# A two-layer decoder in one launch: half the projections in the rotary attention, queries of the recurrence on another engine, and 23 unread products on TensorE

## The chip, the cores and the metric

The kernel runs on one core of a Trainium2 chip, in one launch. The time is the device time of that launch in microseconds; three runs of the kernel before gave 2126.2, 2126.6 and 2127.64 us, median 2126.6 us. Engines are named as in the profile: PE is TensorE (PEld its weight loads), DVE is VectorE, ACT is ScalarE, POOL is GpSimd, SP is SyncE, which here only issues DMAs.

## What is computed

The input x is 64 sequences of 64 tokens with 128 features. Six sublayers are added to it in turn. The change touches the first two:

```python
# 1. attention, 16 heads of 8 features, causal, rotary positions
q = (x @ wq + bq).reshape(B, S, 16, 8);  k = (x @ wk + bk).reshape(B, S, 16, 8)
rot_even = x_even * cos - x_odd * sin          # for q and for k
rot_odd  = x_even * sin + x_odd * cos
x = x + softmax(q @ k.T / sqrt(8) + causal) @ v @ wo + bo

# 2. recurrence (mLSTM in its parallel form), 4 heads of 32 features; k = v = the context
log_fg = log_sigmoid(fg);  cs = cumsum(log_fg)
log_D  = cs - cs.T + ig.T  (below the diagonal);  D = exp(log_D - max)
C = (q @ k.T / sqrt(32)) * D
h = (C / (max(|sum C|, exp(-max)) + eps)) @ v
x = x + (h - mean(h)) * rsqrt(var(h) + 1e-5) * scale
```

Then follow a mixture of experts, a second attention (no rotary positions, slopes instead), a cross attention and a layer of soft experts.

## The kernel before

The 4096 tokens are 32 tiles of 128 tokens (two sequences each). x stays on chip as `xs` (tokens on partitions) and, normalised and transposed, as `xnT` (features on partitions). Each sublayer is one block: every engine has its own program, a loop of turns written out in full, and semaphores join them. In turn t an engine works on several tiles at once, each at another step (tile t+4 is projected while tile t is transposed), so the order within a turn is the order of the source. At a block's start SP issues the loads of its constants; the engines wait for all of them (`consts_in`).

**Attention** (`attention(..., layer)`, both layers). In a turn PE does: probabilities times values (L376), transposes of the probabilities (L387), the output projection (L398), the projections of queries and keys (L408), of values (L419), a transpose of the inverse sums (L429), a transpose of the next sublayer's normalised x (L283), and the scores (L444 for mask and slopes, L448). In layer 0 there are four projections instead of two: `wq`, `wk` and the same with neighbouring columns swapped, `wqs`, `wks`, since a rotary turn needs each feature and its partner on the same partition. DVE adds the bias and multiplies by cosine or sine (L510, four instructions into `terms`), and POOL adds the two halves to `qT` (L537) and `kT` (L541), spreads the keys by head (`kblk`, L548) and takes the reciprocal root of the norm (L264, L266). DVE's turn otherwise is: two row maxima (L469, L470), a subtraction (L474), sums (L480), reciprocals and their copy `inv` (L484, L486), the update of x (L493, L500), its statistics (L245, L250) and the normalisation (L273). ACT does the exponentials and copies out of PSUM.

**Recurrence** (`mlstm`). First a chain for the gates of all tiles at once: products with the gate weights (L687, L690), transposes (L695), DVE (L781, L786), two ACT functions with a table load between them (L890, L892), DVE (L789), a product for the running sum (L699), DVE, a transpose (L701), a running minimum on DVE (L798), a transpose (L703). Meanwhile POOL separates the queries by head for the first two tiles (`q2`, L860) and writes the selector `sel` (L864). Then 32 turns: PE adds mask, selector and query products into `p_x` (L746, L749, L756), multiplies by the values (L721) and projects the values (L734); ACT takes the exponential (L902), copies the values (L913) and squares (L922); DVE multiplies (L812), scales the heads (L824), adds to x (L837) and forms the normaliser (L833, L840, L841, L843); POOL turns that into a scale (`hrs`: L873, L875, L877), separates the queries of a later tile (L860) and takes the root for the next norm (L264, L266).

Of the kernel before, what the change touches and what calls it, by code (L numbers as in the profile page):

```python
# [16 lines left out]
ACT = mybir.ActivationFunctionType  # L17
# [5 lines left out]
P = 128  # L23
# [277 lines left out]
def attention(nc, g, io, layer):  # L301
    rope = layer == 0
    R = 4
    names = ["wq", "wk", "wv", "wo"] + (["wqs", "wks"] if rope else [])
    with Mem(nc, f"at{layer}") as m:
# [7 lines left out]
        if rope:  # L313
            table = m.sb("table", [P, 4, S])
            cols = m.sb("cols", [P, 5])
# [3 lines left out]
            terms = m.sb("terms", [P, 2, 4, P])  # L319
            bvb = m.sb("bvb", [P, P])  # L320
# [13 lines left out]
        qk_done, v_done, v_copied = m.sem("qk_done"), m.sem("v_done"), m.sem("v_copied")  # L334
        q_terms, k_terms, q_ready, k_ready, kblk_ready = (m.sem(n) for n in ("q_terms", "k_terms", "q_ready", "k_ready", "kblk_ready"))
        s_done, maxed, exped, centred, c_exped = (m.sem(n) for n in ("s_done", "maxed", "exped", "centred", "c_exped"))
# [6 lines left out]
        block = m.stack.enter_context(nc.Block())  # L343
        first, last = -5, NT + 3
        half = NH * S // 2
        HH = NH // 2

        @block.sync
        def _(sync):
            for dst, src in loads:  # L350
                sync.dma_start(dst, src).then_inc(consts_in, 16)

        @block.tensor
        def _(pe):
# [7 lines left out]
            def turn(t, u):  # L362
# [28 lines left out]
                if has(k):  # L391
# [6 lines left out]
                    pe.matmul(p_y[:, 0:D], oT[:, u % 2, :], w["wo"][:, :], start=True, stop=True).then_inc(y_done, 1)  # L398
                k = t + 4
                if has(k):  # L400

                    if has(k - 1):
                        if rope:
                            pe.wait_ge(k_terms, 2 * k)
# [50 lines left out]
        def _(dve):  # L455
            dve.memset(vblk[:, :, :, :, :], 0.0).then_inc(zeroed, 1)
            dve.wait_ge(consts_in, 16 * len(loads))
            if rope:
                dve.tensor_copy(bvb[:, :], cols[:, 4:5].to_broadcast([P, P])).then_inc(bv_spread, 1)
                dve.wait_ge(bv_done, 1)  # L460
                dve.tensor_tensor(bo[:, :], p_v[:, 0:D], bo[:, :], ALU.add).then_inc(bo_made, 1)

            def turn(t, u):
# [31 lines left out]
                if has(k):  # L495
# [5 lines left out]
                    norm.dve_stats(dve, k, u % 2)  # L501
                k, v = t + 4, u % 2
                if rope and has(k):

                    dve.wait_ge(qk_done, k + 1)
                    if has(k - 2):
                        dve.wait_ge(k_ready, k - 1)
                        dve.wait_ge(q_ready, k - 1)
                    for i in range(4):
                        dve.scalar_tensor_tensor(  # L510
                            terms[:, v, i, :].rearrange("p (b s) -> p b s", b=PER),
                            p_qk[:, i * P:(i + 1) * P].rearrange("p (b s) -> p b s", b=PER), cols[:, i:i + 1],
                            row_bc(table[:, i, :], PER), ALU.add, ALU.mult).then_inc(q_terms if i < 2 else k_terms, 1)
                k, v = t + 4, u
# [12 lines left out]
        @block.gpsimd  # L527
        def _(pool):
            pool.wait_ge(consts_in, 16 * len(loads))

            def turn(t, u):
                k, v = t + 3, (u + 3) % R
                if rope and has(k):
                    pool.wait_ge(q_terms, 2 * (k + 1))
                    if has(k - R):
                        pool.wait_ge(s_done, k - R + 1)
                    pool.tensor_tensor(qT[:, v, :], terms[:, v % 2, 0, :], terms[:, v % 2, 1, :], ALU.add).then_inc(q_ready, 1)  # L537
                    pool.wait_ge(k_terms, 2 * (k + 1))
                    if has(k - R):
                        pool.wait_ge(kblk_ready, k - R + 1)  # L540
                    pool.tensor_tensor(kT[:, v, :], terms[:, v % 2, 2, :], terms[:, v % 2, 3, :], ALU.add).then_inc(k_ready, 1)  # L541
# [80 lines left out]
def mlstm(nc, g, io):  # L622
# [3 lines left out]
    with Mem(nc, "ml") as m:  # L626
# [54 lines left out]
        def _(pe):  # L681
# [10 lines left out]
            for hf in range(2):  # L692
# [14 lines left out]
            def turn(t):  # L707
# [29 lines left out]
                if has(k):  # L737

                    pe.wait_ge(q_ready, k + 1)
                    if has(k - 2):  # L740
# [112 lines left out]
        def _(pool):  # L853
            pool.wait_ge(consts_in, 16 * len(loads))

            def heads_apart(k):
                if has(k):
                    if has(k - 2):
                        pool.wait_ge(x_done, k - 1)
                    pool.tensor_tensor(q2[:, k % 2], row_bc(g["xnT"][:, k * P:(k + 1) * P], 2), col_bc(pair[:, :], P), ALU.mult).then_inc(q_ready, 1)  # L860

            for k in range(2):
                heads_apart(k)
            pool.tensor_copy(sel[:, :, :], col_bc(hot[:, :], S)).then_inc(sel_made, 1)  # L864

            def turn(t):
                k = t - 3
                if has(k):
                    r = hrs[:, k % 2, :]
                    pool.wait_ge(n_step, N_STEPS * (k + 1))  # L870
                    if has(k - 2):
                        pool.wait_ge(h_made, k - 1)
                    pool.tensor_tensor(r, nm[:, k % 2, :], nm[:, k % 2, :], ALU.mult).then_inc(r_step, 1)  # L873
                    pool.wait_ge(r_step, 2 * k + 1)
                    pool.tensor_tensor(r, r, ssq[:, k % 2, :], ALU.add).then_inc(r_step, 1)  # L875
                    pool.wait_ge(r_step, 2 * k + 2)
                    pool.tensor_tensor(r, r, g["neghalf"][:, :], ALU.pow).then_inc(h_rstd, 1)  # L877
                heads_apart(t + 2)
                if has(t - 4):
                    norm.pool_rstd(pool, t - 4, t % 2)  # L880
# [5 lines left out]
        def _(act):  # L886
# [4 lines left out]
            act.wait_ge(logs, 1)  # L891
            act.activation(expn[:, :, :], nabs[:, :, :], ACT.Ln, bias=1.0).then_inc(logs, 1)  # L892
            act.wait_ge(u_made, 2)

            def turn(t):
# [1093 lines left out]
def shape_constants():  # L1989
# [15 lines left out]
    cos, sin, scale = np.cos(angle), np.sin(angle) * sign, float(HD) ** -0.5  # L2005
    c["c_rope8"] = np.concatenate([cos * scale, sin * scale, cos, sin], 1)
    inv = np.float32(1) / np.float32(10000) ** (np.arange(0, XD, 2, dtype=np.float32) / np.float32(XD))
# [63 lines left out]
```

## Time and profile before

| what | value |
|---|---|
| median of three runs | 2126.6 us |
| the profiled execution, its own time | 2125.46 us |
| its span, first to last instruction | 2123.7 us |
| mean granted TensorE clock (1 is 2.4 GHz) | 0.962 |
| busy: PE, DVE, ACT, POOL | 1893.1, 1459.8, 1435.1, 1140.9 us |
| first load and norm | 0 to 49 us |
| rotary attention | 49 to 263 us |
| recurrence | 264 to 397 us |
| experts and all that follows | 398 to 2124 us |

The profile is one execution on the chip. An instruction's row in the timeline gives start, duration, engine, source line, operation and the tile it writes and reads; in square brackets stands how long its engine had been idle before and what released it.
### The profile page before, as it was taken

What the parts mean: (1) busy time and instruction counts of PE and PEld (TensorE: products, weight loads), DVE (VectorE), ACT (ScalarE), POOL (GpSimd) and SP (SyncE); (2) the same over time, 40 slices, a digit from 0 to 9 for tenths busy, and PEclk for the clock granted to TensorE, in tenths of its full rate; (3) what the DMA queues carried; (4) which work ended last, traced back from release to release, by engine and by line L of the source; (5) the groups of instructions that cost most, each with busy time, mean ns of one, the idle gap of its engine ahead of it and who ended that gap; (6) DMA issues with size and microseconds to landing.
All of it is one profiled execution on the core that took longest, in us unless ns stands there. A gap on an engine that the chain in (4) does not pass through costs nothing. (4 is left out here: it accounts for less than half of the span.)

```text
span 2123.7 us, 62575 instructions
## 1 busy us (share of the span) xinstructions
PE 1893.1 (89%) x23534; PEld 1491.2 (70%) x23534; DVE 1459.8 (69%) x3882; ACT 1435.1 (68%) x4139; POOL 1140.9 (54%) x1477
## 2 busy tenths in 40 slices
PE   5899887479999999799969999966999999999898
PEld 3577655267777777466648888745888888888787
DVE  7699748555655555477746766668777777777567
ACT  5588635388888888488857888747666666666542
POOL 5566449478888889555523333218544444445520
PEclk9999969789999999799989999998999999999999
DMA  3000000332222222000011111120000000000101
GB/s 88 11 2 3 2 7 3 73 99 70 71 71 72 70 74 82 20 2 2 2 37 32 33 36 32 26 69 3 5 15 8 12 18 5 15 15 3 55 8 38
DMA packets 55961, 68.44 MB, mean 32 GB/s; under 512 B 9446, under 2 KB 34038, under 8 KB 55406
## 3 DMA queue, kind: packets, MB, share of 16 engines
q1 hardware_dynamic: 46446, 60.25, 9.8%
q10 hardware_dynamic: 9216, 4.20, 0.7%
q8 instruction: 189, 3.10, 0.6%
q14 instruction: 110, 0.90, 0.1%
HBM read 51.59 MB, written 4.44 MB: 26 GB/s over the span
## 5 line engine op out<-in xcount | busy, mean ns | idle before, releaser
L1021 POOL TENSOR_TENSOR ff_hl<-ff_hid,ff_hh 128x512 fp32r<-128x512 f32 x272 | 352.6, 1310 | 94.3 <-ACT ff_hh L1266 87.2
L1886 POOL TENSOR_TENSOR sm_zsum<-sm_zsum,sm_logits 128x512 f32<-128x512 f32 x120 | 154.8, 1290 | 275.2 <-ACT sm_logits L1912 273.5
L1187 DVE TENSOR_TENSOR ff_hid<-ff_p_b,ff_gates 128x512 f32<-128x512 f32 x240 | 164.6, 686 | 159.0 <-ACT ff_p_b L1255 158.2
L1929 ACT ACTIVATE sm_sT<-sm_p_s 128x512 f32<-128x512 f32 x128 | 69.5, 594 | 221.1 <-PE sm_p_s L1722 221.1
L581 ACT ACTIVATE at_pr<-at_p_s,at_small 128x64 f32<-128x64 f32 x512 | 155.3, 329 | 62.5 <-DVE at_small L469 62.5
L1266 ACT ACTIVATE ff_hh<-ff_hid 128x512 fp32r<-128x512 f32 x272 | 169.8, 624 | 35.5 <-DVE ff_hid L1187 35.5
L1255 ACT ACTIVATE ff_p_b<-ff_p_h,ff_b 128x512 f32<-128x512 f32 x240 | 157.1, 655 | 24.0 <-PE ff_p_h L1084 18.9
L1898 POOL TENSOR_TENSOR sm_logits<-sm_logits,sm_peak 128x512 f32<-128x512 f32 x128 | 163.1, 1296 | 12.5 <-ACT sm_comb L1947 11.8
L1736 PE MATMUL sm_p_l<-g_phi,g_xnT 128*128 128x256 f32 x512 | 142.3, 404 | 26.8 <-ACT sm_logits L1957 25.4
L548 POOL TENSOR_TENSOR at_kblk<-at_kT,at_heads 128x512 f32<-128x512 f32 x128 | 132.0, 1052 | 35.1 <-PE at_p_s L448 24.0
L1770 PE MATMUL sm_p_y<-sm_w,sm_sT 128*32 128x128 f32 x4096 | 125.4, 274 | 9.1 <-ACT sm_combT L1919 8.4
L1835 DVE TENSOR_REDUCE sm_rmax<-sm_p_l 128x2 f32<-128x512 f32 x128 | 88.3, 690 | 62.4 <-PE sm_p_l L1736 61.7
L1736 PEld LDWEIGHTS sm_p_l<-g_phi,g_xnT 128*128 128x128 f32 x512 | 91.0, 196 | 55.2 <-ACT sm_logits L1957 28.0
L1778 PE MATMUL sm_p_o<-sm_yy,sm_combT 128*64 128x129 f32 x2048 | 127.9, 276 | 1.4 <-issue 0.8
L1082 PE MATMUL ff_p_h<-ff_xh,ff_w1h 128*128 128x512 f32 x272 | 113.4, 417 | 14.1 <-ACT ff_p_b L1255 11.0
L1770 PE MATMUL sm_p_s<-sm_w,sm_sT 128*32 128x128 f32 x4096 | 124.9, 273 | 0.5 <-issue 0.5
L1770 PEld LDWEIGHTS sm_p_y<-sm_w,sm_sT 128*32 128x32 f32 x4096 | 107.6, 110 | 22.7 <-ACT sm_sT L1929 11.6
L1867 DVE TENSOR_TENSOR sm_yy<-sm_p_y,sm_wb 128x512 f32<-128x512 f32 x128 | 88.0, 691 | 49.1 <-PE sm_p_y L1770 49.1
L1778 PEld LDWEIGHTS sm_p_o<-sm_yy,sm_combT 128*64 128x64 f32 x2048 | 110.5, 136 | 16.0 <-DVE sm_yy L1867 13.0
L1536 ACT ACTIVATE xa_pr<-xa_p_s,xa_sm 128x128 f32<-128x128 f32 x256 | 91.8, 391 | 39.7 <-DVE xa_sm L1448 39.7
L264 POOL TENSOR_TENSOR xa_n_rstd<-xa_n_mv,g_eps 128x1 f32<-128x1 f32 x32 | 20.2, 630 | 179.4 <-DVE xa_n_mv L250 179.4
L1770 PEld LDWEIGHTS sm_p_s<-sm_w,sm_sT 128*32 128x32 f32 x4096 | 113.6, 110 | 1.4 <-issue 1.3
(304 smaller groups left out, 5670.8 us busy)
## 6 DMA issues: line engine op xcount, KB each, us to landing
ff_gates<-kept_gates SPq DMA_DIRECT2D x120, 256.0 KB, 3.1
xa_kturn<-xa_ksin SPq DMA_DIRECT2D x128, 64.0 KB, 2.0
sm_w<-in_w_soft SPq DMA_DIRECT2D x8, 512.0 KB, 3.5
ff_whole<-in_L_ffn_rW SPq DMA_DIRECT2D x30, 128.0 KB, 3.8
early_xs<-in_x ACTq DMA_DIRECT2D x32, 64.0 KB, 1.9
ld_ctx<-in_ctx ACTq DMA_DIRECT2D x32, 64.0 KB, 2.0
x_kept<-early_xs SPq DMA_DIRECT2D x1, 2048.0 KB, 7.5
g_xnT<-x_kept SPq DMA_DIRECT2D x1, 2048.0 KB, 8.7
```

Source lines behind the costliest of these rows:

```text
L548: op = pool.tensor_tensor(kblk[:, v % 2, b, :, :], row_bc(kT[:, v, b * S:(b + 1) * S], HH), col_bc(heads[:, :], S), ALU.mult)
L581: op = act.activation(pr[:, v, h * S:(h + 1) * S], p_s[0][:, h * S:(h + 1) * S], ACT.Exp, bias=small[:, v, 0, h:h + 1], accum_out=small[:, ...
L1021: eng.tensor_tensor(hl[:, q, :], hid[:, q, :], hh[:, q, :].bitcast(F32), ALU.subtract).then_inc(h_split, 1)
L1082: pe.matmul(p_h[n % PH][:, :], w1h[:, c, :], xh[:, u, :], start=True, stop=False)
L1187: dve.tensor_tensor(h, p_b[c % 2][:, :], gates[:, n % GR, :], ALU.mult).then_inc(scaled, 1)
L1255: act.activation(into, p_h[(NC_FF * t + c) % PH][:, :], ACT.Gelu, bias=b1[:, c:c + 1]).then_inc(gelud, 1)
L1266: act.activation(hh[:, q, :], hid[:, q, :], ACT.Copy).then_inc(h_rounded, 1)
L1736: mm = pe.matmul(p_l[h][:, a * CW:(a + 1) * CW], xnT[:, t * P:(t + 1) * P], phi[:, c % 2, :], start=True, stop=True)
L1770: mm = pe.matmul((p_y, p_s)[j % 2][a][SP * k:SP * (k + 1), (b * CQ + q) * D:(b * CQ + q + 1) * D], sT[:, j % 2, a, b, n_ * SP:(n_ + 1) * S ...
L1778: mm = pe.matmul(p_o[j % 2][b * S:(b + 1) * S, a * E1:a * E1 + D + 1], combT[:, j % RING_C, q, a, b * S:(b + 1) * S], yy[:, j % 2, a * PER ...
L1886: pool.tensor_tensor(z, z, logits[:, j % RING_L, :, :], ALU.add).then_inc(summed, 1)
L1898: pool.tensor_tensor(here, here, row_bc(peak[:, c % 2, :], TU), ALU.subtract).then_inc(centred, 1)
```

## The change

Three things, all in the first two sublayers.

1. **Rotary attention.** Only `wq` and `wk` are loaded and projected. DVE writes for queries and keys the product with the sine first and the one with the cosine after it. The sine parts go through two DMAs per tile on SP's queue, which move even partitions to odd ones and back (`turned`), and POOL adds cosine part and turned sine part. `terms` has three buffers instead of two, `turned` two; the projections and the terms run one turn earlier (`LEAD` 5 instead of 4).
2. **Recurrence, queries.** `q2` is made by ACT, two copies with a scale per partition for each tile, at the end of a turn, and no longer by POOL.
3. **Recurrence, chain of the gates.** PE runs 16, 4 and 3 products whose result nobody reads (`keep_busy`) ahead of its three waits in that chain.

```diff
-    names = ["wq", "wk", "wv", "wo"] + (["wqs", "wks"] if rope else [])
+    names = ["wq", "wk", "wv", "wo"]
...
+        LEAD = 5 if rope else 4
+        first, last = -LEAD - 1, NT + 3
... (sync)
+            for k in range(NT if rope else 0):
+                sync.wait_ge(rope_terms, 4 * (k + 1))
+                if has(k - 2):
+                    sync.wait_ge(q_ready, k - 1)
+                    sync.wait_ge(k_ready, k - 1)
+                for odd in range(2):
+                    sync.dma_start(turned[1 - odd:P:2, k % 2, :, :], terms[odd:P:2, k % 3, 1, :, :]).then_inc(rope_turned[k % 2], 16)
... (tensor)
-                    for i, n in enumerate(["wq", "wqs", "wk", "wks"] if rope else ["wq", "wk"]):
+                    for i, n in enumerate(["wq", "wk"]):
... (vector)
+                    if has(k - 3):
+                        dve.wait_ge(k_ready, k - 2)
+                        dve.wait_ge(q_ready, k - 2)
+                        dve.wait_ge(rope_turned[(k - 3) % 2], 32 * ((k - 3) // 2 + 1))
+                    for part in (1, 0):
+                        for i in range(2):
+                            dve.scalar_tensor_tensor(
... (gpsimd)
-                    pool.wait_ge(q_terms, 2 * (k + 1))
+                    pool.wait_ge(rope_turned[k % 2], 32 * (k // 2 + 1))
+                    pool.wait_ge(rope_terms, 4 * (k + 1))
-                    pool.tensor_tensor(qT[:, v, :], terms[:, v % 2, 0, :], terms[:, v % 2, 1, :], ALU.add).then_inc(q_ready, 1)
+                    pool.tensor_tensor(qT[:, v, :], terms[:, k % 3, 0, 0, :], turned[:, k % 2, 0, :], ALU.add).then_inc(q_ready, 1)
... (mlstm, tensor)
+            def keep_busy(n):
+                for _ in range(n):
+                    pe.matmul(p_n[:, 0:W], identb[:, :], mask[:, :], start=True, stop=True)
+            keep_busy(16)
             pe.wait_ge(gate_step, 4)
... 
+            keep_busy(4)
             pe.wait_ge(u_made, 3)
...
+            keep_busy(3)
             pe.wait_ge(max_made, 1)
... (mlstm, scalar)
+            def heads_apart(k):
+                if has(k):
+                    if has(k - 2):
+                        act.wait_ge(x_done, k - 1)
+                    for i in range(2):
+                        act.activation(q2[:, k % 2, i, :], g["xnT"][:, k * P:(k + 1) * P], ACT.Copy, scale=pair[:, i:i + 1]).then_inc(q_ready, 1)
+            for k in range(2):
+                heads_apart(k)
             act.wait_ge(u_made, 2)
...
+                if t >= 0:
+                    heads_apart(t + 2)
```

In the middle of the rotary attention one turn of PE stands before as follows (`at_p_qk` are the projections, `at_p_s` the scores):

```order
L376 MATMUL at_p_o<-at_pT,at_vblk 32x64 x16
L387 MATMUL at_p_t<-g_ident,at_pr 128x128 x8
L398 MATMUL at_p_y<-at_wo,at_oT 128x128
L408 MATMUL at_p_qk<-g_xnT,at_wq 128x128
L408 MATMUL at_p_qk<-g_xnT,at_wqs 128x128
L408 MATMUL at_p_qk<-g_xnT,at_wk 128x128
L408 MATMUL at_p_qk<-g_xnT,at_wks 128x128
L419 MATMUL at_p_v<-at_wv,g_xnT 64x64 x4
L429 MATMUL at_p_o<-g_ident,at_inv 128x128
L283 MATMUL at_p_y<-g_ident,at_n_xn 128x128
L444 MATMUL at_p_s<-at_bias,at_pick 128x512 x2
L448 MATMUL at_p_s<-at_kblk,at_qT 64x512 x4
```

Two products are gone and the rest is in the same order; the same turn of PE with the change, under its own line numbers:

```order
L387 MATMUL at_p_o<-at_pT,at_vblk 32x64 x16
L398 MATMUL at_p_t<-g_ident,at_pr 128x128 x8
L409 MATMUL at_p_y<-at_wo,at_oT 128x128
L419 MATMUL at_p_qk<-g_xnT,at_wq 128x128
L419 MATMUL at_p_qk<-g_xnT,at_wk 128x128
L430 MATMUL at_p_v<-at_wv,g_xnT 64x64 x4
L440 MATMUL at_p_o<-g_ident,at_inv 128x128
L283 MATMUL at_p_y<-g_ident,at_n_xn 128x128
L455 MATMUL at_p_s<-at_bias,at_pick 128x512 x2
L459 MATMUL at_p_s<-at_kblk,at_qT 64x512 x4
```

The projections there are of tile t+5, not t+4.

In the chain of the gates PE has with the change these rows, from the transposes of the gates on (`ml_p_n` is written by nobody else until the loop):

```order
L708 MATMUL ml_p_x<-g_ident,ml_gT 128x128 x8
L715 MATMUL ml_p_n<-ml_mask,ml_identb 128x256 x16
L719 MATMUL ml_p_h<-ml_logf,ml_tri 128x128
L715 MATMUL ml_p_n<-ml_mask,ml_identb 128x256 x4
L722 MATMUL ml_p_h<-g_ident,ml_nu 128x128
L715 MATMUL ml_p_n<-ml_mask,ml_identb 128x256 x3
L725 MATMUL ml_p_h<-g_ident,ml_negM 128x128
L768 MATMUL ml_p_x<-ml_mask,ml_identb 128x256
```

Without the three rows of L715 it is the order before. In the loop of the recurrence, POOL's rows of one turn before, from one `hrs` to the next:

```order
L873 TENSOR_TENSOR ml_hrs<-ml_nm 128x4
L875 TENSOR_TENSOR ml_hrs<-ml_hrs,ml_ssq 128x4
L877 TENSOR_TENSOR ml_hrs<-ml_hrs,g_neghalf 128x4
L860 TENSOR_TENSOR ml_q<-g_xnT,ml_pair 128x256
L264 TENSOR_TENSOR ml_n_rstd<-ml_n_mv,g_eps 128x1
L266 TENSOR_TENSOR ml_n_rstd<-ml_n_rstd,g_neghalf 128x1
```

and ACT's rows of one turn with the change, where the queries now stand:

```order
L926 ACTIVATE ml_dd<-ml_p_x,ml_uu 128x64 x4
L937 ACTIVATE ml_vb<-ml_p_n 128x2x4x32
L292 ACTIVATE g_xnT<-ml_p_n 128x128
L946 ACTIVATE ml_sq<-ml_p_h 128x128
L913 ACTIVATE ml_q<-g_xnT,ml_pair 128x128 x2
```

POOL's row of `ml_q` moved to the end of ACT's turn, as two.

## Rows read from the trace of the kernel before

**Rows 1.** Busy time by stretch: stretch, length, each engine (instructions), clock, DMA, GB/s.

```profile
97.07:237.01 139.94, 139.94 (x1708) 103.31 (x1704) 129.27 (x408) 115.36 (x552) 96.77 (x169) 1.00 0.01 2
281.00:311.00 30.00, 30.00 (x319) 21.98 (x320) 12.36 (x69) 12.80 (x49) 14.51 (x31) 0.50 0.01 1
312.00:380.00 68.00, 55.31 (x1012) 40.60 (x1008) 56.13 (x311) 37.98 (x161) 62.40 (x133) 1.00 0.01 3
```

**Rows 2.** Timeline of PE, rotary attention: a projection, first and last of 25 turns.

```profile
97.07 1.39 PE L376 MATMUL at_p_o<-at_pT,at_vblk 128*32 128x64 f32 x32
...
146.86 0.39 PE L408 MATMUL at_p_qk<-g_xnT,at_wks 128*128 128x128 f32 x2
...
237.01 1.39 PE L376 MATMUL at_p_o<-at_pT,at_vblk 128*32 128x64 f32 x32
```

**Rows 3.** Timeline of DVE, rotary attention: with projections, then without (from 242 us).

```profile
148.07 1.12 DVE L510 SCALAR_TENSOR_TENSOR at_terms<-at_p_qk,at_cols,at_table 128x128 f32<-128x128 f32 x4
...
242.82 0.68 DVE L469 TENSOR_REDUCE at_small<-at_p_s 128x8 f32<-128x512 f32 x1
...
248.15 0.40 DVE L273 TENSOR_SCALAR at_n_xn<-early_xs,at_n_mv,at_n_rstd 128x128 f32<-128x128 f32 x1 [1.07 <-POOL at_n_rstd L266]
...
248.46 0.69 DVE L469 TENSOR_REDUCE at_small<-at_p_s 128x8 f32<-128x512 f32 x1
```

**Rows 4.** Tile `xa_kturn` of the cross attention, on-chip copy: issue to landing.

```profile
DMA to landing us min/median/max: 2.0/2.0/3.8
```

**Rows 5.** Timeline of SP and PE at the start of the rotary attention.

```profile
51.66 0.43 SPq L351 DMA_DIRECT2D at_wks<-in_w_wks  x1
...
62.44 0.63 PE L408 MATMUL at_p_qk<-g_xnT,at_wqs 128*128 128x128 f32 x2
62.87 0.64 PE L408 MATMUL at_p_qk<-g_xnT,at_wk 128*128 128x128 f32 x2
...
65.73 0.63 PE L408 MATMUL at_p_qk<-g_xnT,at_wqs 128*128 128x128 f32 x2
```

**Rows 6.** Timeline of the chain of the gates.

```profile
273.39 1.89 POOL L864 COPY ml_sel<-ml_hot 128x2048 f32<-128x2048 f32 x1
273.98 1.45 DVE L786 SCALAR_TENSOR_TENSOR ml_nabs<-ml_gates 128x128 f32<-128x128 f32 x1
275.36 0.28 DVE L787 SCALAR_TENSOR_TENSOR ml_centre<-ml_scale,ml_centre 128x128 f32<-128x128 f32 x1
277.87 0.77 PE L699 MATMUL ml_p_h<-ml_logf,ml_tri 128*128 128x128 f32 x2 [4.44 <-DVE ml_logf L789]
```

**Rows 7.** Busy time by stretch, columns as in rows 1.

```profile
256.00:260.00 4.00, 2.73 (x39) 1.96 (x37) 1.50 (x10) 0.83 (x3) 1.48 (x4) 1.00 0.00 0
276.00:277.00 1.00, 0.00 (x0) 0.00 (x0) 0.00 (x0) 1.00 (x1) 0.00 (x0) 0.98 0.00 0
386.00:388.00 2.00, 0.35 (x1) 0.14 (x1) 1.21 (x9) 0.45 (x2) 1.76 (x5) 0.55 0.00 0
```

**Rows 8.** Timeline of PE at the end of the recurrence.

```profile
385.04 0.68 PE L721 MATMUL ml_p_h<-ml_vb,ml_cc 64*64 64x65 f32 x16 [1.55 <-DVE ml_hh L824]
```

**Rows 9.** Tile `ml_hrs`: durations min/median/max in ns, first and last start in us.

```profile
L873 POOL TENSOR_TENSOR ml_hrs<-ml_nm x32: 202/202/240, 292.4 to 391.5; 128x4 f32<-128x4 f32 x32
```

**Rows 10.** Timeline of the recurrence's loop; from 380 us on without new queries.

```profile
318.55 0.45 PE L756 MATMUL ml_p_x<-ml_q,early_ctxT 64*64 64x128 f32 x8
...
326.92 0.28 PE L746 MATMUL ml_p_x<-ml_mask,ml_identb 128*128 128x256 bf16 x1 [0.63 <-POOL ml_q L860]
...
379.82 0.45 PE L756 MATMUL ml_p_x<-ml_q,early_ctxT 64*64 64x128 f32 x8
...
384.60 0.29 DVE L824 TENSOR_TENSOR ml_hh<-ml_p_h,ml_hrs 128x128 f32<-128x128 f32 x1 [0.25 <-POOL ml_hrs L877]
...
387.46 0.29 DVE L824 TENSOR_TENSOR ml_hh<-ml_p_h,ml_hrs 128x128 f32<-128x128 f32 x1 [0.65 <-POOL ml_hrs L877]
```

**Rows 11.** Timeline of ACT in the first load: a copy with a scale per partition.

```profile
44.91 0.46 ACT L214 ACTIVATE early_cnT<-ld_tp,g_gbx 128x128 f32<-128x128 f32 x1
```

More of the change, by code:

```diff
@@ L314, in attention @@
             table = m.sb("table", [P, 4, S])
-            cols = m.sb("cols", [P, 5])
+            cols = m.sb("cols", [P, 3])
             bo = m.sb("bo", [P, D])
@@ L318, in attention @@
                       (bo[:, :], io["w0_bo"].rearrange("(a d) -> a d", a=1).to_broadcast([P, D]))]
-            terms = m.sb("terms", [P, 2, 4, P])
+            terms = m.sb("terms", [P, 3, 2, 2, P])
+            turned = m.sb("turned", [P, 2, 2, P])
             bvb = m.sb("bvb", [P, P])
@@ L334, in attention @@
         qk_done, v_done, v_copied = m.sem("qk_done"), m.sem("v_done"), m.sem("v_copied")
-        q_terms, k_terms, q_ready, k_ready, kblk_ready = (m.sem(n) for n in ("q_terms", "k_terms", "q_ready", "k_ready", "kblk_ready"))
+        rope_terms, q_ready, k_ready, kblk_ready = (m.sem(n) for n in ("rope_terms", "q_ready", "k_ready", "kblk_ready"))
+        rope_turned = m.sems("rope_turned", 2)
         s_done, maxed, exped, centred, c_exped = (m.sem(n) for n in ("s_done", "maxed", "exped", "centred", "c_exped"))
@@ L343, in attention @@
         block = m.stack.enter_context(nc.Block())
-        first, last = -5, NT + 3
+        LEAD = 5 if rope else 4
+        first, last = -LEAD - 1, NT + 3
         half = NH * S // 2
@@ L398, in turn @@
                     pe.matmul(p_y[:, 0:D], oT[:, u % 2, :], w["wo"][:, :], start=True, stop=True).then_inc(y_done, 1)
-                k = t + 4
+                k = t + LEAD
                 if has(k):
@@ L458, in _ @@
             if rope:
-                dve.tensor_copy(bvb[:, :], cols[:, 4:5].to_broadcast([P, P])).then_inc(bv_spread, 1)
+                dve.tensor_copy(bvb[:, :], cols[:, 2:3].to_broadcast([P, P])).then_inc(bv_spread, 1)
                 dve.wait_ge(bv_done, 1)
@@ L501, in turn @@
                     norm.dve_stats(dve, k, u % 2)
-                k, v = t + 4, u % 2
+                k, v = t + LEAD, (t + LEAD) % 3
                 if rope and has(k):
                     dve.wait_ge(qk_done, k + 1)
[L506 to L513, printed above, removed]
+                    if has(k - 3):
[5 more added lines that the diff above has]
+                            dve.scalar_tensor_tensor(
+                                terms[:, v, part, i, :].rearrange("p (b s) -> p b s", b=PER),
+                                p_qk[:, i * P:(i + 1) * P].rearrange("p (b s) -> p b s", b=PER), cols[:, i:i + 1],
+                                row_bc(table[:, 2 * i + part, :], PER), ALU.add, ALU.mult).then_inc(rope_terms, 1)
                 k, v = t + 4, u
@@ L533, in turn @@
                 if rope and has(k):
-                    pool.wait_ge(q_terms, 2 * (k + 1))
+                    pool.wait_ge(rope_turned[k % 2], 32 * (k // 2 + 1))
+                    pool.wait_ge(rope_terms, 4 * (k + 1))
                     if has(k - R):
                         pool.wait_ge(s_done, k - R + 1)
-                    pool.tensor_tensor(qT[:, v, :], terms[:, v % 2, 0, :], terms[:, v % 2, 1, :], ALU.add).then_inc(q_ready, 1)
-                    pool.wait_ge(k_terms, 2 * (k + 1))
+                    pool.tensor_tensor(qT[:, v, :], terms[:, k % 3, 0, 0, :], turned[:, k % 2, 0, :], ALU.add).then_inc(q_ready, 1)
                     if has(k - R):
                         pool.wait_ge(kblk_ready, k - R + 1)
-                    pool.tensor_tensor(kT[:, v, :], terms[:, v % 2, 2, :], terms[:, v % 2, 3, :], ALU.add).then_inc(k_ready, 1)
+                    pool.tensor_tensor(kT[:, v, :], terms[:, k % 3, 0, 1, :], turned[:, k % 2, 1, :], ALU.add).then_inc(k_ready, 1)
                 if has(k):
@@ L737, in turn @@
                 if has(k):
-                    pe.wait_ge(q_ready, k + 1)
+                    pe.wait_ge(q_ready, 2 * (k + 1))
                     if has(k - 2):
@@ L854, in _ @@
             pool.wait_ge(consts_in, 16 * len(loads))
[L856 to L863, printed above, removed]
             pool.tensor_copy(sel[:, :, :], col_bc(hot[:, :], S)).then_inc(sel_made, 1)
@@ L892, in _ @@
             act.activation(expn[:, :, :], nabs[:, :, :], ACT.Ln, bias=1.0).then_inc(logs, 1)
+            act.wait_ge(consts_in, 16 * len(loads))
+            def heads_apart(k):
[6 more added lines that the diff above has]
+                heads_apart(k)
             act.wait_ge(u_made, 2)
@@ L2005, in shape_constants @@
     cos, sin, scale = np.cos(angle), np.sin(angle) * sign, float(HD) ** -0.5
-    c["c_rope8"] = np.concatenate([cos * scale, sin * scale, cos, sin], 1)
+    c["c_rope8"] = np.concatenate([cos * scale, -sin * scale, cos, -sin], 1)
     inv = np.float32(1) / np.float32(10000) ** (np.arange(0, XD, 2, dtype=np.float32) / np.float32(XD))
@@ L2046 @@
         arrays["w1_" + n] = a["L1_attn_W" + n[1]].T
-    arrays["w0_wqs"], arrays["w0_wks"] = a["L0_attn_wq"][:, swap], a["L0_attn_wk"][:, swap]
     bq, bk = a["L0_attn_bq"], a["L0_attn_bk"]
-    arrays["w0_cols"] = np.stack([bq, bq[swap], bk, bk[swap], a["L0_attn_bv"]], 1)
+    arrays["w0_cols"] = np.stack([bq, bk, a["L0_attn_bv"]], 1)
     arrays["w0_bo"] = a["L0_attn_bo"]
```

4 lines of the change are left out of this document (1 added, 3 removed).

## The prediction, made before the change was run

> **What bounds the kernel now.** I read the page's slices first: PE is busy nearly everywhere, so its total (89%) says little about one stage; the granted clock dips only around the recurrence. The chain of waits ends in the soft experts, but blocks follow one another, so time saved in an early block should arrive at the end whole. So I took the busy time by stretch of the two sublayers that change, then their timelines.
>
> Rotary attention: PE is busy in all 139.94 us of its middle, DVE in 129.27, ACT in 115.36 [rows 1]. 24 turns lie between the first and the last row of L376: 139.94 / 24 = 5.83 us a turn, and the reader sees no idle time on PE [rows 2]. It looks bound by PE. But after the last projection PE has four products less and DVE four terms less, and a turn still lasts 248.46 - 242.82 = 5.64 us; there DVE waits 1.07 us for POOL's root before it normalises [rows 3]. So a second ring, DVE's row maxima to `inv`, statistics, POOL's root, normalisation, next row maxima, stands 0.19 us behind PE.
>
> Recurrence: from 281 to 311 us PE is busy all the time at clock 0.50, then the clock is 1.00 and POOL is the fullest engine [rows 1]. A steady turn is (379.82 - 318.55) / 20 = 3.064 us; PE waits for POOL's `ml_q` [rows 10]. 68 us are 22.2 turns, so by turn POOL is busy 2.81 us, DVE 2.53, PE 2.49, ACT 1.71 [rows 1].
>
> **The change, part by part.**
>
> *Start of the attention.* Two loads fewer: each holds SP 0.43 us [rows 5], so the last load leaves 0.9 us earlier. A round of four projections and terms takes 65.73 - 62.44 = 3.29 us, a projection 62.87 - 62.44 = 0.43 [rows 5]; with two it is 2.43. Now four rounds instead of three precede the first scores: 9.7 against 9.9 us. Together -1.0 us. Bounds: +1 (the first turned halves are waited for) and -2.5 (the rounds are hidden and three get shorter); -1.0 is the row's own arithmetic.
>
> *Turn of the attention.* PE loses two projections of at most 0.39 us [rows 2]. That takes PE out of the lead, and DVE's ring of 5.64 us is next. DVE keeps its four terms, 1.12 us in all; in the ring without them there is an idle 1.07 us [rows 3], the cover in which they lie. Its new waits are for work of earlier turns. 24 x (5.83 - 5.65) = -4.3 us. Bounds: 0, if the terms stick out by 0.2 us, and -4.6. The two DMAs: an on-chip copy of 64 KB landed 2.0 us after issue, at worst 3.8 [rows 4]. With two issues of 0.43 it is 2.9 us, at worst 4.7. Terms are now made a turn (5.65 us) ahead of POOL's use, which followed at once before, so this is hidden. Queued behind POOL's new wait are `kT`, `kblk` and the root for which DVE's normalisation waits.
>
> *Chain of the gates.* POOL writes `sel` from 273.39 to 275.28, and DVE's L786, begun at 273.98, ends 0.15 us after it, at 1.45 us; the next instruction of the same kind and size takes 0.28 [rows 6]. I read it as held up by POOL. With the queries gone from POOL, `sel` starts some 1.1 us earlier, and ends about when L786 begins: -1.1 us (bounds 0 and -1.2). ACT makes the first queries after its two functions, when it would wait anyway.
>
> *The unread products.* PE idles 4.44 us before L699 [rows 6], and the clock falls at the end of the microsecond from 276 [rows 7]. A 256-column product alone shows 0.28 us [rows 10]; sixteen 65-column ones took 0.68 [rows 8], scaled to 256 columns 0.17 each. So sixteen take 2.7 to 4.5 us. What is left to fill after the shorter chain is 3.3: no cost at 2.7, which I take, 1.2 us at worst. The other seven fill shorter waits.
>
> If the clock stays: L699 to the first L873 is 277.87 to 292.4 us [rows 6, 9], nearly all at half clock [rows 1]. PE's part would halve, but a table load and the exponentials do not; from 0 to -5.7 (half of what lies after 281 us), I take -3.0.
>
> *Turn of the recurrence.* From the first to the last L873 are 391.5 - 292.4 = 99.1 us for 31 turns [rows 9]. Without a query on POOL, what is next is a ring of DVE and POOL: L824 to L843, then L873 to L877, then the next L824. The end of the loop shows it without queries: 387.46 - 384.60 = 2.86 us, with DVE waiting for L877 [rows 10]. DVE's and PE's 2.5 us and ACT's 1.71 plus two copies stay below. ACT's copies: a copy with a scale took 0.46 us [rows 11], so at most 2.63. 31 x 2.86 = 88.7, or -10.4 us: -4.1 from the clock (31 x 3.064 = 95.0) and -6.3 from POOL. Bounds: 0 and -12.
>
> Sum: -1.0 - 4.3 - 1.1 - 3.0 - 10.4 = -19.8. From the profiled execution's 2125.46 that is 2105.7; the median of the runs stands 1.1 us above that execution, so I forecast **2106.8**.
>
> **Does the clock stay?** The trace shows both. From 256 to 260 PE ran 39 products and the clock stayed at 2.4 GHz [rows 7]. But at the end of the recurrence it fell just after 386.2 us [rows 7], although sixteen product instructions had run at 385.04, only 1.55 us after the ones before [rows 8]. So short waits alone are no safety. The Trainium skill, "TensorE: Matmul & The Clock Gate", section "Why this matters for your kernels", says throughput drops are avoided by leaving no long idle gap between bursts. By that rule the unread products would hold the clock for certain, and the sum would be the forecast's; rows 8 speak against so simple a rule, and I keep a quarter for the other way.
>
> **Rivals.**
>
> *The clock falls in the chain after all.* For it: the fall at 386.2 us with products on both sides. Against: the new products are full-width and more of them. Then the loop starts cold as before, the first eight or so turns keep their time, and 22 turns gain 3.064 - 2.86 = 0.2 us: -1.0 - 4.3 - 1.1 - 4.5 = -10.9, or 2115.7.
>
> *ACT becomes the bound of the recurrence.* ACT takes x and the values of the same turn in order; 2.63 us of work plus waits of 0.6 us would be 3.2 us a turn. 31 x 3.2 = 99.2: the loop gains nothing, 2117. Against: PE runs a turn ahead of ACT.
>
> *The attention gains nothing.* DVE's terms and its added waits stick out of the 1.07 us; the turn stays at 5.83: 2111.
>
> *The turned halves come late, and it is slower.* Place: POOL's wait for `turned`, with the root behind it. POOL is busy 96.77 / 24 = 4.03 us of a turn [rows 1], so 1.6 us are idle; from 5.65 - 0.9 + 1.6 = 6.4 us to landing, each microsecond lengthens the 32 turns by about one. At 7 us the other gains are gone; at 8 us it is +51 - 20, or 2158. For it: only the stride of two partitions, which has no row; against: 3.8 us at worst [rows 4].
>
> **How the numbers follow.** Forecast 0.56; clock falls 0.25; ACT 0.08; attention 0.08; late halves 0.03. The range reaches from 2101 (each of the three largest terms at its better end) to 2118, which takes in all rivals but the last. A change under 0.2% (4.3 us) cannot be told from none here: faster means under 2122.3. Faster 0.92, within 0.2% 0.05, slower 0.03.
>
> **What would show it.** Right: L387 of the attention repeats every 5.65 us with idle time on PE before `inv`; DMAs of `turned` land in 2 to 3 us and POOL does not wait for them; L786's successor takes 0.3 us; the clock is 1.00 from the chain to the end of the loop; L887 repeats every 2.86 us, its 31 turns taking 89 us, and DVE waits for L891. Wrong: a clock of 0.50 in the first turns of the recurrence; ACT without idle time there; POOL waiting for a DMA in the attention; a turn of 5.8 us with DVE full.

## The result: faster by 0.4%, half of what was forecast

The changed kernel took 2116.97 us (median of 9 runs, 2111.22 to 2121.4) against 2126.2 us before in the same comparison: ratio 0.996, 95% interval 0.9948 to 0.9972, or 9 us less. A second comparison (e9 below) gave 0.9954. The forecast was 2106.8, or 19.8 us less.

The profiled execution of the changed kernel took 2120.2 us, one of the slower of the nine, with a span of 2118.4 us. The 5.3 us between the two spans divide by block (from SP's first load in one block to its first load in the next) so:

| us | before | changed | difference | forecast |
|---|---|---|---|---|
| first load | 49.39 | 49.00 | -0.4 | 0 |
| rotary attention | 214.26 | 211.28 | -3.0 | -5.3 |
| recurrence, gates and loop | 134.59 | 128.05 | -6.5 | -14.5 |
| the unchanged blocks behind | 1725.4 | 1730.1 | +4.7 | 0 |

The block borders are in SP's timeline of the changed kernel:

```profile
49.00 0.33 SPq L354 DMA_DIRECT2D at_wq<-in_w_wq  x1
...
260.28 1.28 SPq L689 DMA_DIRECT2D ml_wg<-in_w_mgates  x3
...
388.33 0.33 SPq L1068 DMA_DIRECT2D ff_gw<-in_L_ffn_gW  x1
```

**Attention, changed.** The turn in PE's timeline, then the tile `turned`:

```profile
96.89 1.39 PE L387 MATMUL at_p_o<-at_pT,at_vblk 128*32 128x64 f32 x32
102.54 1.39 PE L387 MATMUL at_p_o<-at_pT,at_vblk 128*32 128x64 f32 x32
...
136.57 1.39 PE L387 MATMUL at_p_o<-at_pT,at_vblk 128*32 128x64 f32 x32
142.59 1.39 PE L387 MATMUL at_p_o<-at_pT,at_vblk 128*32 128x64 f32 x32
...
233.48 1.39 PE L387 MATMUL at_p_o<-at_pT,at_vblk 128*32 128x64 f32 x32
```

```profile
  POOL at_qT L551: 15.9, 1
  PEld at_p_s L455: 2.0, 1
busy tenths in 40 slices 0111000000000000000000000000000000000000
DMA to landing us min/median/max: 1.7/1.9/3.4
```

The turn is mostly 5.65 to 5.66 us where it was 5.83 [rows 2]; a few are longer, such as 142.59 - 136.57 = 6.02, and the mean of 24 is (233.48 - 96.89) / 24 = 5.69. The turned halves land in 1.9 us (median), and POOL waits for one exactly once, at the very start. PE now has idle time; busy time from 96.89 to 238 us (stretch, length, PE, PEld, DVE, ACT, POOL with instructions, granted clock, DMA share, GB/s):

```profile
96.89:238.00 141.11, 132.31 (x1638) 95.36 (x1659) 130.12 (x417) 118.78 (x573) 99.62 (x172) 1.00 0.08 25
```

**Gates, changed.** What answers to rows 6, and PE's unread products (L715):

```profile
268.92 1.89 POOL L878 COPY ml_sel<-ml_hot 128x2048 f32<-128x2048 f32 x1 [10.20 <-DMA ml_scale<-in_w_mscale]
271.53 0.29 DVE L808 SCALAR_TENSOR_TENSOR ml_nabs<-ml_gates 128x128 f32<-128x128 f32 x1
...
270.81 1.91 PE L715 MATMUL ml_p_n<-ml_mask,ml_identb 128*128 128x256 bf16 x16
274.16 0.49 PE L719 MATMUL ml_p_h<-ml_logf,ml_tri 128*128 128x128 f32 x2 [1.45 <-DVE ml_logf L811]
```

L808 takes 0.29 us where its predecessor took 1.45 [rows 6]: without the queries, `sel` is written before it and no longer beside it. But the sixteen products last 1.91 us, and PE idles 1.45 us behind them.

**First turns of the loop, changed.** Timelines of PE and of ACT, then busy time by stretch, columns as above:

```profile
277.29 0.45 PE L778 MATMUL ml_p_x<-ml_q,early_ctxT 64*64 64x128 f32 x8
...
279.02 0.45 PE L778 MATMUL ml_p_x<-ml_q,early_ctxT 64*64 64x128 f32 x8
280.60 0.70 PE L756 MATMUL ml_p_n<-ml_centre,early_ctxT 128*128 128x256 f32 x2 [1.13 <-ACT ml_vb L937]
...
285.91 0.70 PE L778 MATMUL ml_p_x<-ml_q,early_ctxT 64*64 64x128 f32 x8
289.83 0.49 PE L778 MATMUL ml_p_x<-ml_q,early_ctxT 64*64 64x128 f32 x4
```

```profile
277.85 1.28 ACT L926 ACT_TABLE_LOAD   x1 [2.90 <-PE ml_p_x L778]
279.15 0.93 ACT L926 ACTIVATE ml_dd<-ml_p_x,ml_uu 128x64 f32<-128x64 f32 x4
279.95 0.32 ACT L930 ACTIVATE ml_en<-ml_en 128x128 f32<-128x128 f32 x1
280.15 0.40 ACT L937 ACTIVATE ml_vb<-ml_p_n 128x256 f32<-128x256 f32 x1
```

```profile
276.00:280.00 4.00, 3.28 (x54) 2.13 (x53) 0.51 (x2) 2.14 (x6) 0.00 (x0) 1.00 0.00 0
280.00:284.00 4.00, 3.40 (x44) 2.81 (x45) 1.38 (x7) 3.70 (x16) 0.00 (x0) 0.75 0.02 4
284.00:300.00 16.00, 16.00 (x175) 12.11 (x174) 8.22 (x49) 8.22 (x32) 7.51 (x18) 0.50 0.01 1
312.00:368.00 56.00, 48.83 (x906) 36.43 (x899) 47.44 (x276) 45.08 (x186) 43.15 (x100) 1.00 0.01 3
```

The clock now stays at 2.4 GHz through the chain, and falls to 1.2 in the loop's third turn (280 to 284: 0.75; the clock's own record says 282.0). Just before it PE waited 1.13 us for ACT's first value copy, which stood behind a table load of 1.28 us and the first exponentials. From there PE is busy all the time at half clock, mostly 3.9 us a turn (289.83 - 285.91), up to 309.3. The steady turns and what sets them, in the tile `hrs` and the list of waits (engine, tile and line <- what it waited for: us in total, times, longest):

```profile
L887 POOL TENSOR_TENSOR ml_hrs<-ml_nm x32: 200/235/237, 286.2 to 381.6; 128x4 f32<-128x4 f32 x32
```

```profile
POOL ml_hrs L887 <- DVE ml_nm L865: 35.9, 32, 15.4
...
DVE ml_hh L846 <- POOL ml_hrs L891: 7.2, 25, 0.6
```

31 turns take 95.4 us, not 88.7: six at 3.9 to 4.2 us, then 25 at 2.85, the ring of DVE and POOL.

### The profile page after: what moved, and what is told of

Same layout as the page of the kernel before. It is cut to its first block and busy times, and to the rows that moved or that the text cites. A ratio compares the mean times of both kernels' runs of the same rounds, so it can differ in the third digit from the quotient of the medians.

```text
span 2118.4 us, 62429 instructions
## 1 busy us (share of the span) xinstructions
PE 1882.6 (89%) x23367; PEld 1481.9 (70%) x23429; DVE 1453.7 (69%) x3882; ACT 1451.0 (68%) x4203; POOL 1119.1 (53%) x1445
## 5 line engine op out<-in xcount | busy, mean ns | idle before, releaser
L1861 DVE TENSOR_REDUCE sm_rmax<-sm_p_l 128x2 f32<-128x512 f32 x128 | 88.3, 690 | 63.3 <-PE sm_p_l L1762 62.6
L1108 PE MATMUL ff_p_h<-ff_xh,ff_w1h 128*128 128x512 f32 x272 | 113.8, 418 | 13.6 <-ACT ff_p_b L1281 10.5
L1095 PE MATMUL ff_p_y<-ff_hh,ff_w2h 128*128 128x512 f32 x272 | 110.1, 405 | 4.6 <-POOL ff_hl L1047 2.5
```

The lines of the kernel that those rows point to most:

```text
L1108: pe.matmul(p_h[n % PH][:, :], w1h[:, c, :], xh[:, u, :], start=True, stop=False)
```

## The experiments

All ratios are to the kernel before, run beside; the block times are from the profile of each kernel, measured as in the table above. *A*: the clock falls because PE waits for ACT in the loop's first turns. *D*: the load on PE over the whole chain or its hole of 1.45 us decides.

### The three parts apart

e1: the edits to the attention alone. e2: `keep_busy` alone. e3: the queries on ACT alone.

> The kernel before with the attention part alone (one projection each for queries and keys, the turned halves by DMA). Theory A (the parts add up as the trace of the changed kernel has them, and what is missing is the clock): the 24 turns give 3.5 to 4.3 us, the start gives nothing, so 3.5 us less than before (ratio 0.998), the granted clock in the gates and the recurrence as in the kernel before. Rival B (the transfers of the turned halves disturb more than they save): no change or slower (1.000 to 1.001).

> The kernel before with the 23 unread products alone; queries stay on POOL, ahead of its sel copy. Theory A (the clock is held through the chain by the products, but falls in the first turns of the loop where TensorE waits for ScalarE's first exponentials): 2 to 3 us less than before, the clock falling again within 6 us of the loop's first product, seven or eight cold turns of 3.9 us. Rival C (the products alone decide the clock and the queries on ScalarE lose it again): the clock stays up in the loop, 7 us or more less than before.

> The kernel before with the queries on ScalarE alone, no unread products. Theory A: the gates' chain is 1.1 us shorter, the clock in the loop is cold for as long as before (about 34 us), and the warm turns, set by GpSimd and VectorE, fall from about 3.1 to 2.86 us: 22 turns by 0.25, 5.5 us, together 5 to 6.5 us less than before. Rival C (the queries on ScalarE lengthen the first turns and cost what they save): within 2 us of before.

| | ratio, interval | attention | recurrence |
|---|---|---|---|
| e1 attention | 0.9982, 0.9969 to 0.9996 | 211.98 | 132.89 |
| e2 products | 0.9992, 0.9979 to 1.0006 | 216.27 | 134.58 |
| e3 queries | 0.9979, 0.9968 to 0.9989 | 215.13 | 131.03 |

Within their intervals the gains add up: 0.18 + 0.08 + 0.21 = 0.47%, against 0.40 and 0.46 for all three. e1 is as expected. e2 brings nothing that shows; its interval (4.5 us less to 1.3 more) still takes in the 2 to 3 us of A, but not the 7 of rival C, and its block of the recurrence is as long as before. Its profile tells why. Busy time by stretch of e2, where the loop's first product starts at 281.5:

```profile
276.00:282.00 6.00, 3.21 (x31) 2.09 (x30) 2.73 (x8) 1.90 (x3) 0.69 (x1) 1.00 0.00 0
282.00:288.00 6.00, 4.87 (x68) 3.17 (x63) 1.11 (x5) 3.89 (x12) 1.22 (x2) 0.78 0.00 1
288.00:300.00 12.00, 12.00 (x135) 9.12 (x137) 4.50 (x27) 4.43 (x18) 5.30 (x11) 0.50 0.00 1
```

The clock stays up through the chain, although PE waits 2.25 us ahead of its running sum there; it falls at 285.3, within a wait of 1.13 us in the loop, and 34 us of half clock follow: as many as before (277.0 to 311.1), only later. (Two of the eleven runs took 2119 us at a mean clock of 0.967 and 0.968, against 0.958 to 0.963 for the others; they have no profile, and whether the clock held in them is open.) The chain's gain of 1.8 us to the first L882 is lost again in two more cold turns. e3 gives 4.5 us (2.3 to 6.8), in the middle a little under the 5 to 6.5: its warm turns are 2.85 us in place of 3.06, but the clock was down for 41 us, nearly all of them in the loop.

### e4: products where the loop waits

```diff
+                    if k == 1:
+                        keep_busy(12, p_h[1])
                     if has(k - 1):
                         pe.wait_ge(v_copied, k)
```

> The changed kernel with 12 more unread products (128x256, into a buffer that nothing reads until three turns later) in the loop's second turn, where TensorE waits 1.13 us for ScalarE's first value copy. Theory A (this wait is what lets the clock fall at 282): the clock stays up, the first eight turns take 2.9 us in place of 3.9, so 7 to 8.5 us less than the changed kernel, 16 to 18 less than before (ratio 0.992). Rival D (the hole of 1.45 us in the gates' chain, or the share of TensorE over the whole chain, decides): the clock falls all the same, the time is the changed kernel's to 1 us (ratio 0.995 to 0.997).

Ratio 0.9935 (0.992 to 0.9949), median 2112.12. The profiled execution took 2106.81, and its clock never fell in the loop:

```profile
276.00:280.00 4.00, 4.00 (x62) 2.91 (x63) 0.49 (x2) 2.44 (x7) 0.00 (x0) 1.00 0.00 0
280.00:284.00 4.00, 4.00 (x72) 3.04 (x73) 1.47 (x8) 4.00 (x17) 0.00 (x0) 1.00 0.02 4
284.00:300.00 16.00, 15.17 (x288) 11.50 (x288) 12.23 (x73) 14.05 (x57) 11.14 (x26) 1.00 0.01 3
```

```profile
L889 POOL TENSOR_TENSOR ml_hrs<-ml_nm x32: 200/235/237, 284.8 to 373.1; 128x4 f32<-128x4 f32 x32
```

31 turns take 88.3 us (the forecast said 88.7), the recurrence's block 119.73. That is A, in this profile, which is the fastest of the six runs. The median gains 13.6 us on the kernel before, not the 16 to 18 of A.

### e5 to e8: which products, or the table load

e5 leaves the 23 products out of the changed kernel; e7 is e5 with the 12 of e4. e6 adds to the changed kernel one line, and e8 has this line and the 12:

```diff
             for k in range(2):
                 heads_apart(k)
+            act.activation(nabs[:, :, :], nabs[:, :, :], ACT.Exp)
             act.wait_ge(u_made, 2)
```

> The changed kernel without its 23 unread products (one projection in attention and queries on ScalarE stay). Theory A (the products hold the clock only up to the loop, which then falls cold anyway): the chain is cold after the gates' first hole, the loop's cold turns are seven to nine, so 2 to 4 us more than the changed kernel (about 0.997 of before). Rival E (the products bring nothing as they stand): within 1 us of the changed kernel (0.9955).

> The changed kernel with one exponential more on ScalarE, of data that nothing reads any more, right after the first query copies, so that the table load of 1.28 us falls into ScalarE's idle 2.9 us ahead of the loop. Theory A (TensorE's wait for the first value copy, 1.13 us, lets the clock fall): the wait is gone or under 0.2 us, the clock stays up, 8 to 10 us less than the changed kernel (0.991 to 0.992 of before). Rival D (the load over the whole chain decides, and only added products hold the clock): the first turn is 1.3 us shorter and the clock falls all the same, 1 to 1.5 us less than the changed kernel (0.995).

> The changed kernel with the 12 unread products in the loop's second turn, but without the 23 in the chain. Theory A (the clock must be up when the loop starts and be kept up there: both sets are needed): the clock falls in the chain, the time is that without any products to 1 us (0.997 of before). Rival F (the 12 alone do it): the time of the kernel with both sets, 2112 (0.9935).

> The changed kernel with the 12 unread products in the loop's second turn and ScalarE's table load ahead of the loop: a candidate for the fastest. Theory A: the clock stays up as with the 12 products alone, and the first turn is up to 1.3 us shorter, less what the 12 products then hold up TensorE (1.4 us): between 0 and 1.3 us less than with the 12 products alone, 0.993 of before. Rival G (the first turn's 1.3 us lies on the chain in full): 1.3 us less than with the 12 products alone.

| | ratio, interval | median | recurrence |
|---|---|---|---|
| e5 none | 0.9962, 0.995 to 0.9975 | 2119.18 | 128.99 |
| e6 table early | 0.9935, 0.9912 to 0.9957 | 2110.33 | 119.39 |
| e7 the 12 alone | 0.9954, 0.994 to 0.9968 | 2115.62 | 122.54 |
| e8 the 12, table early | 0.993, 0.9914 to 0.9945 | 2110.57 | 119.06 |

e5: rival E is nearer; without the 23 products the ratio is the changed kernel's (A's 0.997 lies inside the interval, too). e6: with the table load gone from the first turn the loop runs at 2.4 GHz as A said, and four of its six runs took 2106 to 2110 us, but the other two 2116 and 2121: not every time. Its profile shows one thing more: the clock does fall in the chain, at 274.4 behind a hole of 1.96 us, and is back at 277.8, before the loop; PE's timeline of e6:

```profile
270.42 1.91 PE L715 MATMUL ml_p_n<-ml_mask,ml_identb 128*128 128x256 bf16 x16
274.29 0.69 PE L719 MATMUL ml_p_h<-ml_logf,ml_tri 128*128 128x128 f32 x2 [1.96 <-DVE ml_logf L811]
274.77 1.06 PE L715 MATMUL ml_p_n<-ml_mask,ml_identb 128*128 128x256 bf16 x4
```

The four products of L715 take 1.06 us there and 0.60 where the clock holds. e7 fits neither theory: its clock falls in the chain (272.4), as A said, but the 12 products, run cold, are followed by a rise (282.6) before the third turn:

```profile
276.00:282.00 6.00, 6.00 (x59) 3.96 (x56) 0.98 (x5) 4.08 (x13) 0.00 (x0) 0.50 0.00 0
282.00:288.00 6.00, 6.00 (x100) 4.46 (x98) 1.57 (x9) 4.12 (x16) 0.72 (x3) 0.94 0.01 3
```

e8 is, with e4, e6 and e11, at the front: 14 to 15 us (0.7%) under the kernel before and some 4 to 6 under the changed kernel. Whether the earlier table load adds to the 12 products cannot be told (0.993 and 0.9935). By themselves the 12 are worth no more than the 23: e7 has 0.9954, the changed kernel 0.996 and 0.9954, e5 with neither 0.9962.

### e9 to e15: does the clock fall at one place?

e9, e12 and e13 are the changed kernel, unedited. e10 has `keep_busy(26)` for `keep_busy(16)`, which shrinks the hole before L719 from 1.45 to 0.35 us; e14 is e10 again. e11 is e8 with the 26. e15 is e4 again.

> The changed kernel itself once more. Theory A: the clock falls within 6 us of the loop's first product and seven or eight turns take 3.9 us, as in its first profile, and the blocks behind the recurrence take 1722 to 1726 us like those of the other kernels, not the 1730 of the first profile, whose short falls of the clock far behind the change came by chance; 9 to 10 us less than before (0.9955). Rival H (the change itself costs the later blocks 5 us): they take 1729 to 1731 us again.

> The changed kernel with 26 in place of 16 unread products ahead of the first wait in the chain, so that TensorE's hole of 1.45 us there is nearly filled; the loop's first turns are as they are. Theory A (the wait in the first turns lets the clock fall): it falls all the same, no difference to the changed kernel (0.995 to 0.997 of before). Rival D (the load over the whole chain decides): the clock stays up, 8 us less than the changed kernel (0.9915).

> The changed kernel with all three: 26 products ahead of the chain's first wait, 12 in the loop's second turn, and the table load ahead of the loop. Theory A: the time of the kernel with the two edits of the loop (2106 to 2112, 0.993 of before), with fewer runs near 2112. Rival D: 3 us less than that, since the clock is then held in every execution.

> The changed kernel, a third profile. Theory J (TensorE has two thin places, the hole of 1.45 us in the chain and the wait of 1.13 us in the loop's second turn; with both open the clock falls at one or the other in nearly every execution): it falls between 276 and 283, the recurrence's block takes 128 us. Theory A (only the wait in the loop): it falls near 282, as in the first profile.

> The changed kernel, a fourth profile, expected as the third: 128 us in the recurrence's block by theory J, with the fall at either place; by theory A always near 282. A block of 119 to 120 us would say that the changed kernel itself keeps the clock in some executions.

> The changed kernel with 26 products ahead of the chain's first wait, a second profile. Theory J: one thin place is left, so the clock falls near 282 in some executions and not in others; the seven times measured (two of 2108 to 2109, five of 2116 to 2121) say that a fall, and 127 to 128 us in the recurrence's block, is the likelier here. Rival D: it holds, as in its first profile, 119 us.

> The changed kernel with 12 products in the loop's second turn, a second profile. Theory J: the hole in the chain is left; where the clock falls there the 12 products bring it back before the third turn, so 119 to 123 us in the recurrence's block either way. Theory A: 119 to 120 us, no fall.

| profile | clock falls at | recurrence | blocks behind |
|---|---|---|---|
| changed, first | 282.0, in the loop | 128.05 | 1730.1 |
| e9 changed | 276.9, in the chain | 128.37 | 1723.4 |
| e12 changed | 275.5, in the chain | 128.05 | 1728.8 |
| e13 changed | 280.7, in the loop | 125.62 | 1723.7 |
| e10 hole filled | not | 119.08 | 1726.7 |
| e14 hole filled | 280.6, in the loop | 125.33 | 1724.8 |
| e15 the 12 | not | 118.87 | 1726.3 |
| e11 all filled | not | 118.91 | 1728.9 |

Busy time by stretch of e9:

```profile
270.00:276.00 6.00, 4.32 (x37) 2.98 (x30) 2.49 (x13) 2.92 (x7) 1.89 (x1) 0.99 0.00 0
276.00:280.00 4.00, 3.66 (x34) 2.14 (x33) 1.28 (x5) 0.19 (x2) 0.00 (x0) 0.61 0.00 0
280.00:284.00 4.00, 4.00 (x30) 2.31 (x30) 0.62 (x3) 3.99 (x13) 0.00 (x0) 0.50 0.00 0
```

So A alone falls: in e9 the clock is down before the loop's first wait is reached, behind the hole of 1.45 us. D alone falls too: e14 has the hole filled and its clock falls at 280.6, after the wait of 1.14 us that is left:

```profile
280.25 0.88 PE L756 MATMUL ml_p_n<-ml_centre,early_ctxT 128*128 128x256 f32 x2 [1.14 <-ACT ml_vb L937]
280.93 0.42 PE L768 MATMUL ml_p_x<-ml_mask,ml_identb 128*128 128x256 bf16 x1
```

Theory J has both: two thin places, and with both open the clock fell at one or the other in four profiles of four. With one filled it fell sometimes. With the chain's hole filled it fell in one profile of two (e14, not e10). With the loop's wait closed and the hole left open it fell in one of four, in the chain (e6, not e4, e8, e15), and was back before the loop. e10's seven runs are two of 2108 to 2109 us at a mean clock of 0.967 to 0.971, and five of 2116 to 2121 at 0.960 to 0.964, so its ratio (0.9956, 0.9937 to 0.9974) is the changed kernel's, although its profile shows 119 us. With the 12 products it was up in the loop from the third turn on in every profile (e4, e7, e8, e11, e15). That e10's slower runs are those with a fall is read from their mean clock and not shown; they have no profile, and e13, with a fall, has a mean of 0.967, too. e11 (0.9932, 0.9915 to 0.9949) is no faster than e8: once the loop's wait is closed, closing the hole in the chain brings nothing that shows. Rival H falls: the changed kernel's blocks behind the recurrence took 1723.4 to 1730.1 us, those of all 17 profiles 1722.8 to 1731.6.

## Why the prediction was wrong, step by step

**The step that failed is "if the clock stays".** The forecast gave it 0.56 and the way it went, "the clock falls", 0.25. In the sum this is the -3.0 up to the loop's first L873 and the -4.1 of the clock inside the -10.4. What was right in it: with the clock up, the terms of the recurrence hold. The forecast's -1.1 - 3.0 - 10.4 make 134.59 into 120.1 us; e4, e6, e8, e10, e11 and e15 show 118.9 to 119.7. With a fall that lasts through the first turns the changed kernel and e14 show 125.3 to 128.4. Even so e8 gained 15 of the 19.8 us by its median; 1.7 of the rest are the attention's, and what is left was not traced. Three readings led astray:

- *The products' duration.* The forecast priced sixteen at 2.7 to 4.5 us against 3.3 to fill. What there was to fill was right (1.91 + 1.45 = 3.36). But the products took 1.91 us, or 0.12 us each, so a hole of 1.45 us stayed. The 0.17 us each was scaled by columns from rows 8, whose products are f32 and of 64x64 weights, while these are bf16 and of 128x128; a lower bound under it was missing. Too cheap a filler is no gain: it fills less.
- *The loop's first turns.* The forecast looked for waits in the chain only. In the trace of before PE is cold there and has no idle time at all [rows 1]; ACT's table load is hidden behind the slow products, and comes to light once they are fast.
- *The stretch from 256 to 260 us.* The forecast took it as a sign that the clock outlasts short waits. In the stretch behind it the clock falls, at 263.3, with no wait of PE over 1.74 us:

```profile
260.00:264.00 4.00, 0.66 (x2) 0.28 (x2) 1.61 (x10) 0.56 (x2) 0.74 (x2) 0.91 0.00 0
```

The rival "the clock falls" was right in its mechanism, but put the fall in the chain every time. Its sum of -10.9 (2115.7) lies 1.3 us from the median, and that is in part luck: its attention gains 5.3 us where 3.6 were measured, and its recurrence 5.6 where the four profiles of the changed kernel show 6.2 to 9.0. The lower end of the range, 2101, does not follow from its three terms, which make 2102; nothing hangs on it.

The Trainium skill ("TensorE: Matmul & The Clock Gate", section "Why this matters for your kernels") asks for no long idle gap between bursts; here no wait of PE from the chain on exceeded 1.5 us in the first profile, and the clock fell. The forecast doubted that rule from rows 8, and then priced the doubt at a quarter. The same page's section "A second HAM failure mode: psum-queue depth-cycling" tells of frequent short idles that make the clock swing between its two levels; e9 and e14 show a fall behind such idles (1.45 and 1.14 us), but no swing back and forth.

**Start of the attention: forecast -1.0, measured +0.3** (first L387 30.94 us after the first load, before 30.63). The rounds did get shorter: the first scores begin 18.18 us after the first load, not 19.36. But the gain is lost behind them. PE's timeline, changed, then the first scores before:

```profile
67.18 1.99 PE L459 MATMUL at_p_s<-at_kblk,at_qT 64*64 64x512 f32 x8
...
73.10 1.40 PE L459 MATMUL at_p_s<-at_kblk,at_qT 64*64 64x512 f32 x8
74.43 1.97 PE L398 MATMUL at_p_t<-g_ident,at_pr 128*128 128x128 f32 x8
```

```profile
68.75 1.09 PE L448 MATMUL at_p_s<-at_kblk,at_qT 64*64 64x512 f32 x8
```

In this profile of before, the same eight products took 1.09 us each time. That the edit slows them is not shown: in e2 and e3, without it, the first scores took 1.99 and 1.78 us. The recorded clock is 1.00 there, from 62 to 70 us, in all of them, so the slowness is read from the durations alone. Near 73 us the clock dips once more in 11 of 14 profiles with the edit, and in one of three without (e2). Over all 17 profiles the first L387 or L376 starts 31.5 us after the first load with the edit and 31.5 without it: the term is worth nothing here, and why was not settled.

**Turns of the attention: nearly right.** 5.65 forecast, 5.65 to 5.66 measured, with some of 6.0 and a mean of 5.69, so that 24 turns give 3.4 us in place of 4.3. PE waits for DVE ahead of `inv` in every turn, as the forecast asked. But in these turns DVE no longer waits for POOL's root: the terms take up the whole cover of 1.07 us, and DVE is busy 130.12 of 141.11 us. Over 14 profiles with the edit the block took 211.6 us on average, over the three without it (before, e2, e3) 215.2: -3.6 of the -5.3, the rest being the start and the longer turns. e3's and e2's blocks show that this one number also moves by 2 us without any edit to it.

**Chain: right.** L808 takes 0.29 us. That `sel` was what held its predecessor up is borne out by e5: there `sel` ran later, to 272.12, and the same instruction, begun at 271.37, took 0.90 us and ended 0.15 us behind it, the distance of rows 6. Of the -1.1 and -3.0 to the loop's first L887, the first profile has (292.4 - 263.65) - (286.2 - 260.28) = 2.8, the held clock of e4 4.0.

**Turn of the recurrence: right when warm, 2.85 us against 2.86.** The other rivals went as argued: ACT is not the bound (45.08 of 56 us busy, and DVE waits for POOL's L891), the attention gained, and the turned halves landed in 1.9 us.

**The profiled execution** hides another 4.7 us in blocks that the change does not touch. By the clock's own record they ran 116 us at half clock, before 108 (two of the short dips, at 1056.8 and 1981.8, are not in the profile of before). e9, the same kernel, has 99 us of it and 1723.4 us, so these dips differ between executions. The forecast had read the granted clock as dipping only around the recurrence.

## What to carry to other kernels

Before placing unread products, list each wait of PE on the way to the steady loop, the loop's first turns included, and size the filler from its own measured duration (0.12 us for a 256-column bf16 product here). Holding the clock for a while and then losing it moves the cold stretch and saves nothing that shows (e2, and e5 beside the changed kernel). What paid was closing the last wait ahead of the steady loop: 12 products there beside the 23, or no product at all but the table load moved to where ScalarE idles anyway, each came out some 4 to 5 us below the changed kernel (e4, e6), with intervals that touch its own. Look at several profiles, as one can show the clock held by luck (e10, e14).

## What the runs showed of the hardware

The clock fell with PE busy 3.28 of 4 us and then 3.40 of 4, in waits of at most 1.45 us. The busy share does not tell such a stretch from others: in the steady turns before, PE was busy 55.31 of 68 us and the clock stayed up [rows 1]. What sets them apart was not settled.

Once down, in the loop or into it, the clock stayed so for 20 to 41 us, though PE was busy without a gap in the loop (16.00 of 16 us in the changed kernel). Yet in e7, after twelve full-width products in a row, it came back 10 us after its fall, and in e6, in the chain, after 3.4 us. Among the loop's own products, many of them 32x64 and 64x64, it came back only after the 20 to 41 us; what brings it back was not tested further.

The clock's fall differs between executions of one kernel (275.5 to 282.0). The Trainium skill (same page, section "What's actually happening") says that the number of cold products at a kernel's start varies from run to run; these four profiles show the like for the fall.
